# Logarithm and exponential of the norms from one activation table, and centred weights multiplied behind the patches, in a two-layer vision tower

**Trace summary.** How to read it: one execution, slowest core, us unless ns; L and a number is a source line. 1 busy time by engine, 2 the same in 40 slices (tenths; PEclk the granted TensorE clock), 3 DMA queues, 4 the chain that set the end, 5 groups by cost and what they waited for, 6 DMA issues and landing times.

```text
span 594.3 us, 10411 instructions
## 1 busy us (share of the span) xinstructions
PE 557.6 (94%) x3158; PEld 325.1 (55%) x3158; DVE 376.3 (63%) x899; ACT 336.8 (57%) x734; POOL 81.6 (14%) x97
## 2 busy tenths in 40 slices
PE   0899899999999999999999999999999999998993
PEld 0663334443457666666656656766666766543341
DVE  3946663235778767757767766776775777264471
ACT  0477756856666556546646645655654654757331
POOL 0000000004995110010010010011001001120000
PEclk9999999999999999999999999999999999999998
DMA  7600000004522332332232232233233230000015
GB/s 176 234 1 1 1 0 2 6 9 102 138 79 61 93 86 60 85 93 59 77 93 66 69 93 74 59 94 82 59 87 90 60 78 2 2 0 2 0 35 128
DMA packets 21986, 37.65 MB, mean 63 GB/s; under 512 B 5560, under 2 KB 15224, under 8 KB 21704
## 3 DMA queue, kind: packets, MB, share of 16 engines
q1 hardware_dynamic: 21606, 36.82, 24.0%
q10 hardware_dynamic: 354, 0.50, 0.4%
HBM read 6.07 MB, written 2.41 MB: 14 GB/s over the span
## 4 chain that ended last, share of the span: by engine, by line
PE 88%; ACT 3%; DVE 3%; DMA 2%; issue 1%; SPq 0%; DVEq 0%
PE P L775 86%; DMA X<-x 2%; DVE bst L1378 1%; DVE mx L1601 1%; PE P L1100 1%; PE P L1294 1%; SPq L399 0%; ACT L528 0%; ACT act L550 0%; DVE xn L1391 0%; ACT PT L655 0%; ACT g L701 0%; PE P L928 0%; DVE xhat L1450 0%; PE P L1083 0%
## 5 line engine op out<-in xcount | busy, mean ns | idle before, releaser
L1601 DVE TENSOR_REDUCE mx<-P 112x1 f32<-112x392 f32 x448 | 218.5, 557 | 93.2 <-PE P L775 89.3
L655 ACT ACTIVATE PT<-P 112x392 f32<-112x392 f32 x448 | 188.6, 495 | 26.6 <-PE P L775 25.4
L775 PE MATMUL P<-Ks,Qs 96*112 96x392 f32 x448 | 166.6, 377 | 0.7 <-ACT XV L623 0.6
L775 PE MATMUL P<-PT,XVs 112*64 112x392 f32 x896 | 154.8, 496 | 0.0
L775 PE MATMUL P<-Qs,Ks 98*112 98x392 f32 x448 | 153.0, 347 | 0.8 <-ACT PT L655 0.7
L775 PEld LDWEIGHTS P<-PT,XVs 112*64 112x64 f32 x896 | 61.4, 137 | 80.0 <-issue 74.2
L775 PEld LDWEIGHTS P<-Ks,Qs 96*112 96x112 f32 x448 | 77.4, 175 | 45.4 <-issue 18.8
L663 ACT ACTIVATE CT<-P 128x392 f32<-128x392 f32 x32 | 15.9, 498 | 128.0 <-PE P L775 128.0
L775 PEld LDWEIGHTS P<-Qs,Ks 98*112 98x112 f32 x448 | 78.5, 176 | 4.7 <-ACT PT L655 2.6
L753 POOL TENSOR_TENSOR OUT<-OUT,part 120x448 f32<-120x448 f32 x27 | 31.1, 1152 | 265.0 <-DVE part L1628 265.0
L775 PE MATMUL P<-VBs,CT 128*112 128x130 f32 (+1 forms) x320 | 39.9, 261 | 0.0
(11 more groups left out here) (197 smaller groups left out, 474.9 us busy)
## 6 DMA issues: line engine op xcount, KB each, us to landing
Qs<-QKH SPq DMA_DIRECT2D x64, 98.0 KB, 2.2
Ks<-QKH SPq DMA_DIRECT2D x64, 98.0 KB, 2.1
XVs<-XV SPq DMA_DIRECT2D x32, 196.0 KB, 2.5
Qs<-QKL SPq DMA_DIRECT2D x32, 98.0 KB, 2.1
Ks<-QKL SPq DMA_DIRECT2D x32, 98.0 KB, 2.1
X<-x SPq DMA_DIRECT2D x4, 588.0 KB
wa<-table_a SPq DMA_DIRECT2D x1, 2207.5 KB, 8.2
VBs<-VB SPq DMA_DIRECT2D x32, 65.0 KB, 2.2
```

The costliest lines, as they stand in the source:

```text
L655: nc.scalar.activation(PT[:, u, c * HALF:(c + 1) * HALF], P[0:T, SCORE_BANK + half_in_loop(s, u, c) % RING, 0:HALF], ACT.Exp, scale=float( ...
L775: return nc.tensor.matmul(dst, lhsT, rhs, start=start, stop=stop, **more)
L1601: nc.vector.tensor_reduce(mx[:, s % 2, c, t:t + 1], bank(n)[0:T, :], AX.X, ALU.max)\
```

**Timings so far.**

| | us |
|---|---|
| time, median of 3 runs | 596.64 (596.01 to 597.66) |
| the profiled execution's own time | 596.15 |
| its span in the trace | 594.3 |
| TensorE products (PE) busy | 557.6 (94%) |
| VectorE (DVE) busy | 376.3 (63%) |
| ScalarE (ACT) busy | 336.8 (57%) |
| chain of waits, by engine | PE 88%, ACT 3%, DVE 3%, DMA 2%, issue 1% |

**Computes.**

```python
def tokenizer(x, ...):                       # x: 4 images of 3 x 224 x 224, patches of 8 x 8
    tokens = layernorm(patches, ln1_g, ln1_b) @ W1 + b1
    tokens = layernorm(tokens, ln2_g, ln2_b)                     # TOK2
    tokens = concatenate([tokens, tokens, tokens], axis=1)
    h1 = silu(layernorm(tokens @ Wp1 + bp1, lnp_g, lnp_b))       # POOL3
    return h1 @ Wp2 + bp2

def reference(x, ...):
    h = tokenizer(x, ...)
    h = h + gated(_layernorm(h), ...)        # norm GATE; silu(g), wo
    h = h + experts(_layernorm(h), ...)      # norm MOE0; 4 experts, top 2, relu
    h = h + attention(_layernorm(h), ...)    # norm ATT; 8 heads, softmax
    h = h + moe(_layernorm(h), ...)          # norm MOE1; 8 experts, top 2, gelu
    return h
# layernorm(x) = (x - mean) * rsqrt(var + 1e-5), over 64 features
```

**Change tried.**

`LN` becomes a table set that holds both functions; the load between logarithm and exponential goes. A load of `EXP` is added behind norm MOE0 and one behind the first round of MOE1 (their next functions on ScalarE include a tanh); the load ahead of the high halves of queries and keys goes. On TensorE, the centring of three weights and three bias columns moves from the gap of TOK2 to behind the last patches, in the place of two idle products; the idle products in the gap of POOL3 go, and of TOK2's gap the product for one bias and one idle product remain.

```diff
--- before.py
+++ after.py
@@ -381,7 +381,7 @@
 
             return S + 1 + (S == MOE1)
 
-        LN, EXP, SILU = "natural_log", "exp_and_others", "silu_and_others"
+        LN_EXP, EXP, SILU = "natural_log_exp_and_others", "exp_and_others", "silu_and_others"
 
 
         rows = out.rearrange("b (k i h j cd) d -> b i k h j (cd d)", k=REP, i=NP, h=2, j=OJ)
@@ -518,20 +518,19 @@
             repeat(scalar, 0, 2, {}, two)
             cycle(5, 1)
             turned_patches(6, 0)
-            nc.scalar.preload_act_table_set(LN)
+            nc.scalar.preload_act_table_set(LN_EXP)
             tokens_out(5, 1)
             tokens_out(6, 0)
 
 
             def rstd(dst, variance, small):
                 nc.scalar.activation(dst, variance, ACT.Ln, bias=small).then_inc(act_step, steps.one())
-                nc.scalar.preload_act_table_set(EXP)
                 scalar.wait_ge(act_step, steps.now())
                 nc.scalar.activation(dst, dst, ACT.Exp, scale=-0.5).then_inc(rstd_ready, 1)
 
             def norm(S):
                 if S != TOK2:
-                    nc.scalar.preload_act_table_set(LN)
+                    nc.scalar.preload_act_table_set(LN_EXP)
                 for b in range(B):
                     if b in squared_by_vector(S):
                         continue
@@ -555,6 +554,7 @@
                 scalar.wait_ge(main_full, 2 * B + b + 1)
                 nc.scalar.activation(state[:, b, :], bank(b), ACT.Silu).then_inc(silu_ready, 1)
             norm(MOE0)
+            nc.scalar.preload_act_table_set(EXP)
 
             def exponents(n):
 
@@ -816,7 +815,6 @@
                 project(2 * i + 1, 1)
             repeat(pe, 0, 3, {}, two)
             project(6, 0)
-            busy(6, 2)
 
 
             def norm(S, source=None, count=None, meanwhile=None):
@@ -841,17 +839,18 @@
 
             pe.wait_ge(wb_in, 32)
 
+            def centred_weights():
+
+                mm(P[:, 1, 0:128], A("wp1_t"), Bt("center"))
+                for n, name in enumerate(("bp1", "bp2", "abias")):
+                    last = mm(P[:, 1, 128 + n:129 + n], Bt("center"), col(name))
+                last.then_inc(wp1_full, 1)
+                mm(P[:, 2, 0:128], A("wp2_t"), Bt("center"))
+                mm(P[:, 2, 128:256], A("wo_t"), Bt("center")).then_inc(wp1_full, 1)
+
             def weights(b):
 
                 if b == 0:
-                    mm(P[:, 1, 0:128], A("wp1_t"), Bt("center"))
-                    for n, name in enumerate(("bp1", "bp2", "abias")):
-                        last = mm(P[:, 1, 128 + n:129 + n], Bt("center"), col(name))
-                    last.then_inc(wp1_full, 1)
-                elif b == 1:
-                    mm(P[:, 2, 0:128], A("wp2_t"), Bt("center"))
-                    mm(P[:, 2, 128:256], A("wo_t"), Bt("center")).then_inc(wp1_full, 1)
-                elif b == 2:
                     pe.wait_ge(bias_in, 1)
                     mm(P[:, 0, 0:1], wp1c[:, :], col("ln2_b")).then_inc(bias_full, 1)
                     busy(6, 1)
@@ -861,9 +860,8 @@
                     for h in range(2):
                         last = mm(P[h * D:(h + 1) * D, 5, 0:HEADS * D], A("fold", D), A("vo", D))
                     last.then_inc(vo_full, 1)
-                elif b < B - 1:
-                    busy(7, 1)
-
+
+            centred_weights()
             pe.wait_ge(means_set, 1)
             norm(TOK2, meanwhile=weights)
             pe.wait_ge(wp1_ready, 1)
```

**Effect.** Faster: a run takes 0.69% less time than it did.

The changed kernel took 593.59 us (median of 6 runs, 592.42 to 594.23) where the kernel before took 597.42 us beside it; the ratio is 0.9931 with a 95% interval of 0.9910 to 0.9953. The profiled execution took 592.79 us, with a span of 591.0 us against 594.3 us.

What follows compares the result with a forecast made beforehand. TensorE was taken to set the end almost everywhere (88% of the chain of waits). Gains of 1.28 + 1.00 + 1.2 = 3.5 us off 596.64 gave 593.2 us, range 592.0 to 594.8 us.

Steps and rivals of the forecast that it cites:

- TOK2, forecast 1.28 us: Norm TOK2: the spread starts when the exponential ends and moved weights leave little in the gap, so the whole load, 1.28 us, comes off.
- The loads said to be worth nothing: POOL3, GATE, MOE0, first rounds of ATT and MOE1: VectorE or TensorE has other work meanwhile, so removing the load gains nothing.
- ATT's second round, forecast 1.00 us: Second round of norm ATT: TensorE stands idle for 1.00 us until the exponential, and that comes off.
- MOE1's last round, forecast 1.2 us: MOE1's last round: three loads become two, gelu moves up 1.28 us; VectorE's gating may hold some, so 1.2 us.
- "All of it kept": Behind each gap TensorE's work simply moves up, so the whole 3.5 us stays to the end.
- The way to a slower kernel: Behind POOL3: TensorE pauses without idle products, its clock falls, 8.7 us more less 3.5, ending at 601.8 us; slower 0.03.
- The sum: Whole kernel: 1.28 + 1.00 + 1.2 = 3.5 us, 0.6% off 596.64, giving 593.2 us.

**Why the prediction was right.**

**Main cause.** Three table loads that TensorE waited for are gone, in TOK2 together with the weights that would have filled the gap: 1.27 us in the norm TOK2, 1.09 us in the second round of the norm ATT, 1.29 us in the last round of MOE1, less 0.47 us given back in the attention. That is 3.18 us; with a start that happened to be 0.17 us earlier it is the 3.35 us by which the last output turn is earlier in the profile. With the loads put back in these three places every stage was as long as before the change, within 0.13 us, and the ratio to the kernel before was 1.001; with four loads put back, and two moved, in other places no stage was longer by more than 0.04 us until the clock fell behind them all.

**TOK2, forecast 1.28 us.** It was said that the whole load comes off because the moved weights leave TensorE free for the spread. The stage went from 5.55 to 4.28 us. Both halves are needed: with the new tables but the weights still in the gap it took 5.45 us, since TensorE was then busy until the spread at 45.40 us, with the exponential over at 44.16; with the weights moved but the old tables, 5.56 us.

**The loads said to be worth nothing.** It was said that VectorE's operands for later set the end of POOL3, that token rows on TensorE set that of GATE, with MOE0 like it, and that TensorE has its own products in the first rounds of ATT and MOE1. It held: in POOL3 the spread came well before the multiplication, which stayed 13.04 us behind the first squares of TOK2 even with the idle products put back; in GATE the exponential was over 1.58 us before the spread began. With a load back in the middle of each of these five square roots every stage had the length of the changed kernel, within 0.04 us, up to MOE1's first gates. That such loads leave the clock as it is, too, is not shown: its mean was below 0.991 in six of ten executions with them and in one of twelve of the changed kernel, but these were timed at different times.

**ATT's second round, forecast 1.00 us.** The idle time of TensorE before the spread went, and the stage gained 1.09 us.

**MOE1's last round, forecast 1.2 us.** VectorE was expected to hold back some of the 1.28 us by which the gelu moves up. It measured 1.29 us. By the trace VectorE was not in the way: the next product with gated rows, at 547.75 us, comes 2.07 us after VectorE had gated a pair from 544.71 to 545.68 us, before the gelu began at 545.92.

**"All of it kept".** It was said that the whole gain stays to the end, because TensorE's work behind each gap simply moves up. This was the step that failed, by a small amount: of 3.65 us in the three places 0.47 us is given back between ATT and MOE1. Of it 0.24 us goes at once, between the spread and the first product of the attention (2.35 us before, 2.59 us after), where TensorE now waits for a transfer of keys that it used to find landed; where the other 0.23 us goes stays open. All five profiled executions with the load out of ATT's second round lost 0.43 to 0.52 us there, and the two variants that had it in lost 0.07 and 0.09 us; so some 0.4 us goes with the load.

**The way to a slower kernel.** It was that TensorE pauses behind POOL3 for want of idle products and its clock falls, which was to end at 601.8 us. In the changed kernel the pause was there, 1.33 us, and the clock stayed at 1.00. A fall behind such a pause does happen: with the weights moved and the old tables kept, TensorE stood idle for 1.47 us before the spread of TOK2, and the next eight products ran at the lower level, 4.57 us in place of 2.87. It need not happen: with loads put back in the three places TensorE waited the same 1.47 us there, and the eight products took 2.87 us. That the profile of the changed kernel shows no fall is thus in part luck, and one of its later executions had a mean clock of 0.988 and a span of 593.4 us.

**The sum.** 593.2 us was forecast and 593.59 us measured. That the two are so close is in part luck. The three places gained 3.65 us where 3.48 were forecast, and the 0.47 us given back were not forecast, so the stages gained 3.18 us. The forecast was taken off 596.64 us, while the kernel before took 597.42 us beside the changed one, 3.8 us more than it; the 0.5 us between this and the 3.3 us of the spans stays open. The gain by the trace, 3.3 of 594.3 us, is a ratio of 0.9944, inside both measured intervals (0.9910 to 0.9953, and 0.9930 to 0.9967 when the changed kernel was timed again).

**What to carry to other kernels.**

Eight square roots lost a table load of 1.28 us and only three of these loads counted: for each, find what the next engine was waiting for when the exponential ended, and give it a price only if that was the exponential. Where two engines fill the same gap, shortening one brings nothing until the other is shortened too, so price them together (here 0.1 us or nothing alone, 1.27 us together). Expect a little back further on, where something that used to arrive in time is now waited for (here 0.47 of 3.65 us).

**What the runs showed of the hardware.**

- A table load costs 1.28 us between two functions and no more: logarithm to exponential was 1.90 us with the load (43.09 to 44.99) and 0.62 us without it (42.93 to 43.55). The Trainium skill, page "ScalarE: Activation LUTs", section "What ACT_TABLE_LOAD costs", adds a drain and comes to about 2.66 us for each switch; the trace doesn't show the drain. Section "Table sets: the hidden batching unit" of the same page of the Trainium skill says that one set holds both functions, and the trace agrees: no load stands between them.
- A load of the set that is already in place is still carried out and takes its full 1.28 us: the one at 44.10 us, ahead of POOL3, loads the set that the exponential just used. It costs nothing here, since ScalarE still waits 1.35 us for TensorE behind it.
- The clock of TensorE fell to its lower level (0.50 in the window from 545 to 550 us of one profile, which is 1.2 of 2.4 GHz) in some executions and, by their mean clock, not in others of the same program. The profiles show it in MOE1 and once behind TOK2, in each case after TensorE had waited for other engines (1.01 and 0.78 us in MOE1, 1.47 us in TOK2). In MOE1 it cost 4.5 us in one profile, 1.4 us in another, and in the kernel with three loads put back 0.13 us, as TensorE waits for the gelu there anyhow. The kernel with the three loads had that same wait of 1.47 us in TOK2 and kept its clock at 1.00 there, and the changed kernel had the same waits in MOE1 without a fall. What decides between the two stays open.
